# Key products of a mixture of experts with 256 columns per matmul instead of 128

## What was changed

An item's key products are made with 256 columns per matmul instead of 128. Column tile j takes columns 256 j to 256 j + 255 of F for a group, where before it took 128 columns of each half of F. The two steps per item (h), which were the halves of F for all three groups, become the first two groups and the third group, each with all of F; a bank holds 512 and 256 columns of them instead of 384 and 384. ReLU, square and the turning of the hidden rows work on these parts. The order of the hidden features is another, and the value weights are laid out for it on the host; the value matmuls are as many and as wide as before.

```diff
--- before.py
+++ after.py
@@ -35,6 +35,8 @@
 PASSES = -(-CAP // PT)
 SLOTS = PASSES * E * PT
 FH = F // 512
+FQ = F // NG
+GROUPS = (range(0, 2), range(2, NGT))
 NTOK = B * T
 NT = NTOK // P
 Q = NT // B // NM
@@ -855,6 +857,11 @@
     clear_semaphores(nc, sems + with_l * [k.leaky_in] + with_g * [k.gru_in])
 
 
+def part_of(t, h):
+
+    return t[:, GROUPS[h].start:GROUPS[h].stop].rearrange("p g t -> p (g t)")
+
+
 def experts(nc, k, dram, m, recept):
 
     tag = k.next_run()
@@ -964,9 +971,9 @@
             sb2 = lambda n, s: [c2.enter_context(nc.sbuf_tensor(f"{n}{i}" + tag, s, F32)) for i in range(2)]
             xin = sb2("xin", [P, NGT, P])
             xt = sb2("xt", [P, NGT, KC, 32])
-            rel = sb2("relu", [P, FH, NGT * P])
-            sq = sb2("hidden_rows", [P, FH, NGT * P])
-            hid = sb2("hidden", [P, FH, NGT, KC, 32])
+            rel = sb2("relu", [P, NGT, FQ])
+            sq = sb2("hidden_rows", [P, NGT, FQ])
+            hid = sb2("hidden", [P, NGT, FC, 32])
             yo = sb2("yo", [P, NGT, P])
             x_in = [sem(f"m_x_in{s}") for s in range(2)]
             y_out = [sem(f"m_y_out{s}") for s in range(2)]
@@ -1031,11 +1038,11 @@
                     pe.wait_ge(xt_ready, item + 1)
                     for h in range(FH):
                         pe.wait_ge(rel_ready, item * FH + h + 1)
-                        for g in range(NGT):
+                        for g in GROUPS[h]:
                             for q in range(KC):
                                 for j in range(NG):
-                                    last = pe.matmul(k.banks[2 * s + h][32 * j:32 * j + 32, g * P:(g + 1) * P], xt[s][:, g, q, :],
-                                                     key[s][:, q, h * 512 + j * P:h * 512 + (j + 1) * P],
+                                    last = pe.matmul(k.banks[2 * s + h][32 * j:32 * j + 32, (g % 2) * FQ:(g % 2 + 1) * FQ], xt[s][:, g, q, :],
+                                                     key[s][:, q, j * FQ:(j + 1) * FQ],
                                                      start=(q == 0), stop=(q == KC - 1), tile_position=(0, 32 * j), skip_group_check=True)
                         last.then_inc(key_ps, 1)
 
@@ -1044,12 +1051,11 @@
                     pe.wait_ge(hid_ready, item * FH + FH)
                     pe.wait_ge(yo_ready, item + 1)
                     for g in range(NGT):
-                        for h in range(FH):
-                            for q in range(KC):
-                                for j in range(NG):
-                                    last = pe.matmul(k.banks[4 + s][32 * j:32 * j + 32, g * P:(g + 1) * P], hid[s][:, h, g, q, :],
-                                                     val[s][:, h * KC + q, j * P:(j + 1) * P], start=(h == 0 and q == 0),
-                                                     stop=(h == FH - 1 and q == KC - 1), tile_position=(0, 32 * j), skip_group_check=True)
+                        for f in range(FC):
+                            for j in range(NG):
+                                last = pe.matmul(k.banks[4 + s][32 * j:32 * j + 32, g * P:(g + 1) * P], hid[s][:, g, f, :],
+                                                 val[s][:, f, j * P:(j + 1) * P], start=(f == 0),
+                                                 stop=(f == FC - 1), tile_position=(0, 32 * j), skip_group_check=True)
                     last.then_inc(val_ps, 1)
 
                 keys(0, 0, 16)
@@ -1070,7 +1076,7 @@
                     for h in range(FH):
                         act.wait_ge(key_ps, item * FH + h + 1)
                         act.wait_ge(sq_made, item * FH + h + 1)
-                        act.activation(rel[s][:, h], k.banks[2 * s + h][:, 0:NGT * P], ACT.Relu).then_inc(rel_ready, 1)
+                        act.activation(part_of(rel[s], h), k.banks[2 * s + h][:, 0:len(GROUPS[h]) * FQ], ACT.Relu).then_inc(rel_ready, 1)
 
                 def store(item, s, before):
                     act.wait_ge(val_ps, item + 3)
@@ -1103,11 +1109,11 @@
                 def turn_hidden(item, s):
                     for h in range(FH):
                         dve.wait_ge(rel_ready, item * FH + h + 1 + 2 * FH)
-                        dve.tensor_tensor(sq[s][:, h], rel[s][:, h], rel[s][:, h], ALU.mult).then_inc(sq_made, 1)
+                        dve.tensor_tensor(part_of(sq[s], h), part_of(rel[s], h), part_of(rel[s], h), ALU.mult).then_inc(sq_made, 1)
                         dve.wait_ge(sq_made, item * FH + h + 1 + 2 * FH)
                         if h == 0:
                             dve.wait_ge(val_ps, item + 1)
-                        dve.transpose(hid[s][:, h].rearrange("p g q r -> p (g q r)"), sq[s][:, h]).then_inc(hid_ready, 1)
+                        dve.transpose(hid[s][:, GROUPS[h].start:GROUPS[h].stop].rearrange("p g f r -> p (g f r)"), part_of(sq[s], h)).then_inc(hid_ready, 1)
 
                 dve.sem_inc(sq_made, 2 * FH)
                 dve.sem_inc(rel_ready, 2 * FH)
@@ -1365,7 +1371,7 @@
     w0 = a["L0_cond_W"]
     x = features_first(a["x"], 2).transpose(3, 1, 2, 0)
     wk = a["L1_cond_w_key"].reshape(E, KC, P, F).transpose(0, 2, 1, 3)
-    wv = features_first(a["L1_cond_w_value"], 2).reshape(E, FH, NG, KC, 32, D).transpose(0, 2, 4, 1, 3, 5).reshape(E, P, FC, D)
+    wv = features_first(a["L1_cond_w_value"], 2).reshape(E, NG, FC, 32, D).transpose(0, 1, 3, 2, 4).reshape(E, P, FC, D)
     w2 = features_first(a["L3_cond_w2"], 0).reshape(KC, P, 2, KC, KC, 32, RANK)
     w2 = w2.transpose(1, 2, 6, 0, 4, 3, 5).reshape(P, NPIECE, KC, D)
     b2 = a["L3_cond_b2"].reshape(2, 4, 4, 32, RANK).transpose(0, 4, 2, 1, 3).reshape(1, NPIECE * D)
```

## The program it belongs to

```python
    buf = jnp.zeros((E * C + 1, D), dtype=x.dtype).at[slot].set(xk_flat)
    expert_in = buf[:E * C].reshape(E, C, D)
    h = jnp.square(jax.nn.relu(jnp.einsum('ecd,edf->ecf', expert_in, w_key)))
    expert_out = jnp.einsum('ecf,efd->ecd', h, w_value)
    out_pad = jnp.concatenate([expert_out.reshape(E * C, D), jnp.zeros((1, D), dtype=x.dtype)], axis=0)
    y = out_pad[slot].reshape(B, T, D)
    r = jax.nn.sigmoid(jnp.einsum('btd,ed->bte', xr, w_recept))
    return r * y
```

## Where the time went without the edit

| | before |
|---|---|
| time, median of 3 runs | 10327.94 us |
| lowest and highest | 10316.53 and 10334.97 us |
| the profiled execution, its time | 10327.11 us |
| its span | 10325.4 us |
| TensorE matmuls busy (share of the span) | 9761.2 us (95%) |
| TensorE weight loads | 8386.8 us (81%) |
| VectorE | 5856.7 us (57%) |
| ScalarE | 3395.6 us (33%) |
| key matmuls of the items, busy | 362.0 us, 12288 recorded |
| value matmuls of the items, busy | 360.7 us, 12288 recorded |

### Profiler output for the unedited kernel

One profiled execution on the slowest core, in us unless ns is written; L12 is line 12 of the kernel. 1 busy time (PEld: TensorE's weight loads), 2 busy tenths in 40 slices (PEclk: granted clock), 3 DMA queues, 4 the chain that ended last, 5 costly groups with the idle time before them and its releaser, 6 DMA issues. The chain is left out here.

```text
span 10325.4 us, 674747 instructions
## 1 busy us (share of the span) xinstructions
PE 9761.2 (95%) x306889; PEld 8386.8 (81%) x306895; DVE 5856.7 (57%) x30429; ACT 3395.6 (33%) x18203; POOL 346.6 (3%) x999
## 2 busy tenths in 40 slices
PE   6888789999999889999999889999999889999999
PEld 4555589999999789999999779999999767777777
DVE  3444346666666446666666446666666435555555
ACT  2333223333333223333333223333333212222222
POOL 0000000000000000000000000000000000000000
PEclk9999999999999999999999999999999989999999
DMA  2101350000000350000000440000000440000000
GB/s 95 37 29 37 131 219 5 5 5 5 5 5 5 146 196 5 5 5 5 5 5 5 161 181 5 5 5 5 5 5 5 180 166 10 8 8 8 8 8 11
DMA packets 107473, 448.97 MB, mean 43 GB/s; under 512 B 14962, under 2 KB 64114, under 8 KB 79827
## 3 DMA queue, kind: packets, MB, share of 16 engines
q1 hardware_dynamic: 70994, 379.08, 9.4%
q10 hardware_dynamic: 28672, 12.60, 0.4%
q0 software_dynamic: 5120, 16.78, 0.4%
HBM read 360.11 MB, written 48.30 MB: 40 GB/s over the span
## 5 line engine op out<-in xcount | busy, mean ns | idle before, releaser
L181 PE MATMUL bank<-weights,h_gru 128*2 128x128 f32 x131072 | 4104.2, 273 | 36.9 <-DVE h_gru L835 17.4
L181 PEld LDWEIGHTS bank<-weights,h_gru 128*2 128x2 f32 x131072 | 3387.9, 106 | 614.0 <-DVE h_gru L835 409.1
L181 PE MATMUL bank<-weights,h_leaky 128*2 128x128 f32 (+1 forms) x65536 | 2342.6, 273 | 199.5 <-ACT h_leaky L712 181.7
L181 PE MATMUL bank<-weights,rh_run 128*2 128x128 f32 (+1 forms) x65536 | 2311.1, 273 | 6.3 <-issue 4.2
L181 PEld LDWEIGHTS bank<-weights,h_leaky 128*2 128x2 f32 (+1 forms) x65536 | 1863.8, 97 | 543.2 <-ACT h_leaky L712 468.3
L181 PEld LDWEIGHTS bank<-weights,rh_run 128*2 128x2 f32 (+1 forms) x65536 | 1793.5, 97 | 158.2 <-DVE rh_run L814 72.2
L811 DVE STREAM_TRANSPOSE r_t_run<-bank 128x32 f32<-128x32 f32 (+1 forms) x4096 | 781.0, 229 | 848.5 <-PE bank L181 827.8
L696 ACT ACTIVATE cand_and_keep_run<-h_t_run 128x2 f32<-128x2 f32 (+1 forms) x4096 | 772.4, 208 | 1332.3 <-DVE h_t_run L832 1332.3
L685 ACT ACTIVATE gate_r_run<-r_t_run 128x2 f32<-128x2 f32 (+1 forms) x4096 | 762.2, 206 | 1071.1 <-DVE r_t_run L811 1049.4
L832 DVE STREAM_TRANSPOSE h_t_run<-bank 128x32 f32<-128x32 f32 (+1 forms) x4096 | 781.2, 229 | 481.6 <-PE bank L181 425.4
L688 ACT ACTIVATE zero_and_z_run<-z_t_run 128x2 f32<-128x2 f32 (+1 forms) x4096 | 628.2, 200 | 1283.0 <-DVE z_t_run L816 1283.0
(11 more groups left out here) (159 smaller groups left out, 4541.7 us busy)
## 6 DMA issues: line engine op xcount, KB each, us to landing
weights<-in_w_key SPq DMA_DIRECT2D x64, 2048.0 KB, 11.9
weights<-in_w_value SPq DMA_DIRECT2D x64, 2048.0 KB, 13.2
ada_w_run<-in_w SPq DMA_DIRECT2D x16, 1024.0 KB
xin_run<-expert_in SPq DMA_DIRECT2D x256, 48.0 KB, 10.2
expert_out<-yo_run ACTq DMA_DIRECT2D x256, 48.0 KB, 6.8
weights<-in_wg SPq DMA_DIRECT2D x12, 1024.0 KB, 16.2
weights<-in_ug SPq DMA_DIRECT2D x12, 1024.0 KB, 22.0
expert_in<-zeros_run SPq DMA_DIRECT2D x16, 576.0 KB
```

The lines of the kernel that those rows point to most:

```text
L181: last = pe.matmul(bank[32 * j:32 * j + m, 0:P], states[:, q - chunks.start, :], w[:, q, j * P:(j + 1) * P], start=False, stop=(q == KC - ...
```

## On the chip

The edit hardly moved the run time (-0.25%).

The changed kernel takes 10300.5 us against 10327.94 us (medians of 11 runs each): ratio 0.9975, 95% interval 0.9967 to 0.9983, 27 us faster.

A forecast was written before the change was run, and what follows sets the result against it. TensorE was taken as the limit in the steady part, with DMA also fully busy; up to 8 us above streaming time and 3 to 8 us of code supply were summed to about 8 us off: 10320 us, range 10298 to 10338.

The forecast's parts named there:

- The likeliest case: Whole kernel: time stays within 0.2% of the kernel before; chance 0.73.
- The streaming argument: Experts' second block, keys: four column tiles already stream side by side, 256 columns take twice as long; 8 us left.
- Its pace of 0.43 us per 512 columns: Key products: rate of a same-type 512-column matmul, 0.83 ns per column, so 128 columns take 107 ns.
- the sum of "about 8 us": Whole kernel: total gain forecast after all terms, giving 10320 us.
- code supply: Unexplained idle before keys (27.4 us) and values (13.5 us): loop body loses a quarter of its matmuls, gaining 3 to 8 us.
- The brake: Steady part of the second block: DMA fully busy at 414 GB/s, so faster TensorE soon waits for weights; no size given.
- The uneven split: Second block: two row groups, then one, lengthens no wait, since hidden rows are needed only a whole phase later.
- The way to slower: Key products: longer matmuls of four tiles overlap worse, as by 2 ns per 128 columns, 25 us, 10353 us; slower 0.08.

## Afterwards

### Why the prediction came out as it did

The main cause of the 27 us is code that TensorE meets for the first time. The DMA queue that carries instructions moved three packets of 16.4 KB fewer per span, and the time in which TensorE stood in the middle of an item with no visible cause fell from 40.9 to 8.9 us. With only the width of the key matmuls put back to 128 columns it was 38.1 us again and the whole gain was gone. That new code has this price is shown with no matmul changed: with one pass of the loop written out ahead of it, the kernel before fetched 24 packets more, stood 33.9 us longer and took 1.0043 of its time.

Point by point:

- The direction and the range held: 10320 us were forecast with 10298 to 10338, measured are 10300.5. The likeliest case, within 0.2%, was not met: 0.25% faster, with an interval from 0.17% to 0.33%. The range held by 2.5 us, and in part by luck: two effects larger than any term of the forecast, 32 us less waiting for code and 14 us more waiting for rows, partly cancelled. Without the 14 us given back, the time would by estimate have been near 10286 us, outside the range.
- The streaming argument, that four column tiles already stream side by side and 256 columns take twice as long as 128, was right. The forecast allowed at most 0.12 us per item, 8 us in all; undisturbed items show 0.06 us, under 4 us in all. Its pace of 0.43 us per 512 columns was read off the weight loads of another product, one ahead of each matmul; the matmuls bear it out, six in 2.74 us. But the sum of "about 8 us" is the size of this term alone, and it was a minor one.
- The step that was mis-sized is code supply, "I allow 3 to 8 us". The mechanism was named rightly (the loop body loses a quarter of its matmuls), and the idle time was in view with 40.9 us; 32 us of it went, 78%. The share of code lost was a poor measure of the share of waiting lost. The first blocks of code are there ahead of time, up to the same instruction in both kernels, so the saving comes out of those that are waited for. By the count of instructions the key and value code of a span fills twelve blocks of 256 before and nine after, and about three of either are there in time; six waited for instead of nine, by this estimate, is a third less, so this explains a part only.
- The slower clock behind some pauses was in no term of the forecast: value phases of 7.1 us where 5.45 is the rule, at a granted clock of 0.59 in their first 4 us. Over the four spans of the experts' second block it cost 6.5 us less after than before.
- The brake was right, though not priced. The forecast said that a faster TensorE would soon wait for weights; items waited for their rows, which are asked for behind the weights, 14 us longer (37.7 to 51.7 us), and an item then took 11.33 instead of 10.45 us. With the weight loads cut to a quarter in the changed kernel these waits fell to 23.8 us, which are the four starts of the block.
- The uneven split, two row groups and then one, showed no cost, as said: with the columns put back to 128 and the split, the order and the layout kept, the kernel took 0.9998 of the time before.
- The way to slower, worse overlap of longer matmuls, didn't occur: an undisturbed key phase went from 5.24 to 5.19 us.

In sum: 32 us of late code less, 14 us more waiting for rows, and some 9 us shorter phases (27.4 - 32 + 14). Of these 9, under 4 are the wider matmuls themselves, and the 6.5 us of the clock account for about the rest.

What stays open: why the 12 packets that the change saves were worth 2.7 us of idle time each, when packets added by writing out a pass cost 1.3 to 1.4 us. That wide keys use up a block of 256 instructions more slowly (96 matmuls in 5.2 us instead of 192) would fit: with a pass written out in both kernels, the waits before keys were 11.5 us with wide and 51.5 us with narrow ones, more than the half that half the code would take off. Against it stands that the written-out pass itself cost wide keys nearly as much per packet as narrow ones. So amount and rate are not told apart. How much the weight loads delay code is known at two points only, on two chips: the kernel before stood 40.9 us with full loads and 18.6 us with loads of a quarter.

### What to carry to other kernels

Where an engine stands idle with no visible cause, in the middle of an item and a fixed number of instructions apart, suspect code that has not arrived: compare the place with the count of instructions and the packets of the instruction queue, and look at first passes and the ends of loops. Where an engine runs through short instructions, fewer and longer ones can save such waits even where the arithmetic gains almost nothing, and a loop pass written out can add them. Look at the granted clock behind a pause before pricing it, and take off what the next limit, here the weight loads, gives back.

### What the runs showed of the hardware that was not expected

- A loop whose body is 1536 matmul and weight-load instructions is fetched once: from 1272 to 1380 us, in its later passes, the kernel before shows no packet in the instruction queue. Writing one pass out, which saves a pass of the loop, cost 44 us. The Trainium skill, "Runtime: NRT & Kernel Launch", section "Instruction fetch mechanics", says that kernels prefer full unrolling where possible. No run here unrolled this loop fully; one pass written out made it slower.
- New code is late even beside light traffic: with weight loads of a quarter (116 to 118 GB/s in the block instead of 339 to 346), 18.6 us of pauses remained in the kernel before, the longest 2.0 us.
- The clock granted to TensorE was lower behind some pauses of about 2 us and not behind others. In the second span of the kernel before, pauses of 2.04 and 2.42 us were followed by value phases of 7.1 us instead of 5.45, at 0.59 of full speed in their first 4 us, so they cost nearly twice their own length; a pause of 1.99 us there and one of 2.25 us in the third span were followed by matmuls at a granted clock of 1.00.
